# Softmax sums moved from TensorE to VectorE, with a new order of all engines' bodies, in a fused decoder layer

**Profiler page.** One profiled execution on the slowest core, in us unless ns is written; L12 is line 12 of the kernel. 1 busy time (PEld: TensorE's weight loads), 2 busy tenths in 40 slices (PEclk: granted clock), 3 DMA queues, 4 the chain that ended last, 5 costly groups with the idle time before them and its releaser, 6 DMA issues. The chain is left out here.

```text
span 613.8 us, 19913 instructions
## 1 busy us (share of the span) xinstructions
PE 560.6 (91%) x5736; PEld 506.4 (83%) x5736; DVE 458.1 (75%) x2111; ACT 377.3 (61%) x993; POOL 327.9 (53%) x560
## 2 busy tenths in 40 slices
PE   4589999999999999999999999519999999999992
PEld 3478888788888888888888887418999999999991
DVE  3267888888988988988898987414787687687782
ACT  1147777777877887887887887414635545545530
POOL 2134465666766766765766676430335535536534
PEclk9679999999999999999999999658999999999996
DMA  7865766565556547547556535522687887888820
GB/s 206 223 180 131 200 193 186 158 170 167 151 153 187 156 133 194 163 135 196 161 139 183 149 103 181 176 78 86 180 269 209 270 255 210 262 252 206 292 73 22
DMA packets 90392, 108.03 MB, mean 176 GB/s; under 512 B 14110, under 2 KB 78419, under 8 KB 90350
## 3 DMA queue, kind: packets, MB, share of 16 engines
q1 hardware_dynamic: 82832, 99.32, 56.2%
q0 software_dynamic: 4096, 5.81, 3.2%
q10 hardware_dynamic: 3422, 2.39, 1.4%
HBM read 81.97 MB, written 26.32 MB: 176 GB/s over the span
## 5 line engine op out<-in xcount | busy, mean ns | idle before, releaser
L1544 POOL TENSOR_TENSOR space<-space,mx 100x400 f32<-100x400 f32 x128 | 108.6, 856 | 86.1 <-DVE mx L1167 85.5
L1167 DVE CUSTOM_DVE_ANT_0 space<-bank,cst 100x100 f32<-100x100 f32 x512 | 102.2, 256 | 10.3 <-issue 5.4
L814 PE MATMUL bank<-bxT,w 128*128 128x200 f32 x512 | 92.2, 340 | 2.1 <-ACT bxT L849 2.1
L814 PEld LDWEIGHTS bank<-bxT,w 128*128 128x128 f32 x512 | 88.9, 195 | 2.6 <-ACT bxT L849 2.6
L836 PE MATMUL bank<-w2h,hh 128*100 128x256 f32 x256 | 72.9, 285 | 0.1
L892 ACT ACTIVATE space<-space 100x400 f32<-100x400 f32 x128 | 68.6, 537 | 7.0 <-POOL space L1544 6.9
L836 PE MATMUL bank<-w2h,hl 128*100 128x256 f32 x256 | 71.9, 281 | 0.0
L836 PE MATMUL bank<-w2l,hh 128*100 128x256 f32 x256 | 71.8, 280 | 0.0
L849 ACT ACTIVATE pT<-bank 100x400 f32<-100x400 f32 x128 | 64.3, 503 | 6.0 <-PE bank L612 5.7
L598 PE MATMUL bank<-cst,space 100*100 100x100 f32 x512 | 65.7, 251 | 0.7 <-ACT space L892 0.7
L1527 POOL TENSOR_TENSOR rs<-ve,half 100x1 f32<-100x1 f32 x96 | 53.7, 559 | 17.1 <-ACT x L916 10.0
(11 more groups left out here) (148 smaller groups left out, 1486.4 us busy)
## 6 DMA issues: line engine op xcount, KB each, us to landing
w<-in_w SPq DMA_DIRECT2D x32, 1024.0 KB, 8.3
cT<-in_ctxT SPq DMA_DIRECT2D x32, 361.0 KB, 4.2
keys_d<-khl SPq DMA_DIRECT2D x64, 100.0 KB, 2.5
kM<-keys_d SPq DMA_DIRECT2D x64, 100.0 KB, 2.7
queries_d<-qhl SPq DMA_DIRECT2D x60, 100.0 KB, 2.0
qS<-queries_d SPq DMA_DIRECT2D x30, 200.0 KB, 3.1
slots<-empty SPq DMA_DIRECT2D x5, 650.0 KB, 4.4
space<-slots SPq DMA_DIRECT2D x16, 203.1 KB
```

The lines of the kernel that those rows point to most:

```text
L814: i = mm(psH[q][:, (j % 2) * CAP:(j % 2 + 1) * CAP], w1[:, r, c, j * P:(j + 1) * P], bxT[:, r, c, :], start=c == 0, stop=c == DC - 1)
L1167: i = dve.tensor_tensor_reduce(sc[:, h, :], psS[g % 2][0:S, j * S:(j + 1) * S], dec, 1.0, -3.0e38, ALU.mult, ALU.max, mx[:, h:h + 1])
L1544: pool.tensor_tensor(quad, quad, mx[:, g * HQ:(g + 1) * HQ].rearrange("p (h o) -> p h o", o=1).broadcast_to([S, HQ, S]), ALU.subtract).the ...
```

**Old kernel.**

| what | us |
|---|---|
| median of 3 runs (613.64 to 614.88) | 614.32 |
| the profiled execution, its own time | 615.59 |
| its span in the profile | 613.8 |
| PE busy in the span | 560.6 (91%) |
| DVE busy | 458.1 (75%) |
| ACT busy | 377.3 (61%) |
| POOL busy | 327.9 (53%) |
| mean granted TensorE clock | 0.953 |

**Reference program.**

```python
# self attention, 16 heads of 16, keys and values through a latent of 64
latent = (x @ W_k + x @ W_v) @ W_down_kv
scores = (x @ W_q)_h @ (latent @ W_up_k)_h.T / sqrt(256) * decay
x = layernorm(x + concat_h(softmax(scores) @ (latent @ W_up_v)_h) @ W_o)
# cross attention, one head of 64, over 361 context rows, masked
x = layernorm(x + softmax(mask(q @ k.T / 8)) @ v @ Wo.T + bo)
# 16 experts, top 1, at most 200 tokens each, hidden width 1024
score = softmax(x @ Wg + bg); gate, idx = max(score), argmax(score)
y = relu(buf[e] @ W1[e] + b1[e]) @ W2[e] + b2[e]
x = layernorm(x + where(keep, y * gate, 0))
```

**Change tried.**

- `weigh` drops the products with `onesS`. VectorE sums the exponents of four heads at a time (`denominators`), inverts 16 sums a token (`inverse_sums`), ScalarE spreads the inverses to 16 columns a head (`spread_sums`), TensorE turns them into a free part of the same bank (`turn_sums`), ScalarE copies them out (`put_sums`), and VectorE multiplies by the copy (`weighted`).
- The bodies of all five engines stand in a new order, with other banks; ScalarE's and VectorE's pipelines are one turn deeper (6 for 5).
- Expert 1's weights are loaded after the first routed rows are read back, not in turn 19.
- `keep_busy(n)` issues n products whose result nobody reads: 3 and 14 at the start, 7 in the last two turns, 10 and 6 ahead of the first expert.
- At the end VectorE takes the last expert's second sum ahead of the first scaling, and GpSimd takes both roots earlier among its four indirect stores; each root has a tile of its own.

```diff
                 if isinstance(u, int) and 2 <= u < 2 + N_EMPTY:
                     empty_slots(u - 2)
+                place_queries(b(-3))
                 place_keys(b(-3))
+                load_xN(b(-5))
                 write_queries(p(-1))
+                store(b(-11))
+                load_xT(p(0))
                 load_cT(b(-5))
-                if isinstance(u, int) and u in (18, 19):
-                    load_expert(u - 18)
+                if isinstance(u, int) and u == 18:
+                    load_expert(0)
                 load_xN(b(-4))
                 store(b(-10))
-                load_xT(p(0))
                 write_keys(p(-1))
-                load_xN(b(-3))
                 place_queries(b(-2))
                 load_cT(b(-4))
                 place_keys(b(-2))
-                place_queries(b(-1))
-                store(b(-9))
...
                 load_bz(r, r)
+            load_expert(1)
...
+            def keep_busy(n):
+
+                for _ in range(n):
+                    mm(psT[1][:, 0:D], wq[:, 0, 0:P], wq[:, 1, :], start=True, stop=True)
...
-                for k in range(2):
-                    for j in range(HQ):
-                        rows = slice(j * STRIP, (j + 1) * STRIP)
-                        cols = slice((k * DC + g // 2) * S, (k * DC + g // 2 + 1) * S)
-                        of = vS[:, b.par, g * HQ + j, :] if k == 0 else onesS[:, g % 2, :]
-                        i = mm(psO[rows, cols], of, pT[:, g, j, :], start=g == k == 0, stop=g == Q - 1 and k == 1,
-                               tile_position=(0, j * STRIP))
+                for j in range(HQ):
+                    rows = slice(j * STRIP, (j + 1) * STRIP)
+                    i = mm(psO[rows, (g // 2) * S:(g // 2 + 1) * S], vS[:, b.par, g * HQ + j, :], pT[:, g, j, :],
+                           start=g == 0, stop=g == Q - 1, tile_position=(0, j * STRIP))
                 i.then_inc(s_PV, 1)
+
+            def turn_sums(b):
+
+                if not b.live:
+                    return
+                ready(pe, (e_inv, b), (e_invT, b.back(1)))
+                for c in range(DC):
+                    i = pe.transpose(psI[:, c * S:(c + 1) * S], inv[:, c, :], ident[0:S, 0:S])
+                i.then_inc(s_inv, 1)
 
...
                 b, p = functools.partial(Batch, u), functools.partial(Pair, u)
-                context_values(b(-7), M0, (e_qh, b(-7)))
-                turn(b(-5), 2)
-                scores(b(-4), 0)
-                scores(b(-4), 1)
-                cross_scores(b(-7), M1, (d_lg, b(-10)), (e_x1T, b(-7)))
-                context(b(-6), M0, (e_vh, b(-7)), (d_ql, p(-1)))
-                cross_out(b(-8), M2, (d_z1, b(-6)), (e_o, b(-8)))
...
+                weigh_cross(b(-8), M1, (d_pose, p(-6)), (e_v, b(-4)))
+                cross_query(b(-7), M0, (e_x1T, b(-7)))
+                values(b(-3), M2, (d_lg, b(-10)), (d_z1, b(-6)))
+                latent(p(-1), M1, (e_o, b(-8)), (e_v, b(-4)))
                 weigh(b(-5), 0)
                 weigh(b(-5), 1)
                 weigh(b(-5), 2)
                 weigh(b(-5), 3)
...
+                cross_scores(b(-7), M0, (e_qh, b(-7)))
+                turn(b(-4), 0)
+                keys(p(-1), M1, (d_lat, p(-1)))
                 scores(b(-3), 0)
...
                 turn(b(-4), 1)
...
+                cross_out(b(-8), M2, (e_v, b(-3)), (d_lg, b(-10)))
+                turn_sums(b(-5))
                 scores(b(-3), 1)
+                context_values(b(-7), M0, (d_B, b(-7)))
                 turn(b(-4), 2)
...
+                context(b(-6), M1, (d_kl, p(-1)), (e_o, b(-8)))
+                if isinstance(u, int) and u == B // 2 + 4:
+                    keep_busy(1)
+                turn_x2(b(-9), M0, (e_vh, b(-7)), (e_x2T, b(-10)))
+                out_proj(b(-5), M2, (d_z2, b(-8)), (e_v, b(-3)))
...
                 weigh(b(-4), 0)
                 weigh(b(-4), 1)
                 weigh(b(-4), 2)
                 weigh(b(-4), 3)
...
+                cross_scores(b(-6), M0, (e_o, b(-7)))
+                context_values(b(-6), M2, (e_qh, b(-6)))
+                cross_out(b(-7), M1, (d_lg, b(-9)), (d_ql, p(0)))
+                turn_sums(b(-4))
                 turn(b(-3), 0)
...
                 turn(b(-3), 1)
...
+                if isinstance(u, int) and u == B // 2 + 3:
+                    keep_busy(2)
+                turn_x2(b(-8), M0, (d_B, b(-6)), (e_o, b(-7)))
+                context(b(-5), M2, (e_vh, b(-6)))
+                values(b(-2), M1, (d_z2, b(-7)), (d_ql, p(0)))
+                if isinstance(u, int) and u == 1:
+                    keep_busy(14)
+                scores(b(-2), 0)
+                turn(b(-3), 2)
+                turn_cross(b(-6), M0, (e_x2T, b(-8)), (d_B, b(-6)))
+                scores(b(-2), 1)
+                out_proj(b(-4), M2, (e_kv, b(-5)), (e_v, b(-3)))
+                if isinstance(u, int) and u == B // 2 + 4:
+                    keep_busy(2)
+                places(p(-5), M1, (e_v, b(-2)), (d_z2, b(-7)), (d_lg, b(-9)))
+                scores(b(-2), 2)
+                turn(b(-3), 3)
+                turn_x1(b(-5), M0, (e_BT, b(-6)))
+                scores(b(-2), 3)
+                if isinstance(u, int) and u == B // 2 + 3:
+                    keep_busy(1)
+                logits(b(-8), M2, (d_z1, b(-4)), (e_kv, b(-5)), (d_z2, b(-8)))
 
             turns(pe, body, 5)
...
+            keep_busy(10)
+            for i in range(2):
+                pe.wait_ge(o_row[i], 16 * (B // 2))
+            keep_busy(6)
             rows_in(0, 16)
...
             def exponents(b, g):
                 if not b.live:
                     return
-                ready(act, (p_sub, b, Q, g + 1), (s_PT, b.back(1), Q, g + 1))
+                ready(act, (p_sub, b, Q, g + 1), (s_PT, b.back(1), Q, g + 1), (d_sum, b.back(1), Q, g + 1))
                 act.activation(pr[:, g * HQ:(g + 1) * HQ, :], sc[:, g * HQ:(g + 1) * HQ, :], ACT.Exp).then_inc(e_exp, 1)
+
+            def spread_sums(b):
+                if not b.live:
+                    return
+                ready(act, (d_inv, b), (s_inv, b.back(1)))
+                for c in range(DC):
+                    heads = inv16[:, c * 2 * HQ:(c + 1) * 2 * HQ].rearrange("s (o j x) -> s j o x", o=2, x=1)
+                    i = copy(inv[:, c, :].rearrange("s (j o d) -> s j o d", j=HQ, o=2), heads.broadcast_to([S, HQ, 2, HD]))
+                i.then_inc(e_inv, 1)
+
+            def put_sums(b):
+                if not b.live:
+                    return
+                ready(act, (s_inv, b), (d_aT, b.back(1)))
+                copy(invT[:, :], psI).then_inc(e_invT, 1)
 
...
-            def sums(b):
-                if not b.live:
-                    return
-                ready(dve, (s_PV, b, Q))
-                dve.reciprocal(rec[:, :], psO[:, DC * S:2 * DC * S]).then_inc(d_rec, 1)
+            def denominators(b, g):
+                if not b.live:
+                    return
+                ready(dve, (e_exp, b, Q, g + 1))
+                if g == 0:
+                    ready(dve, (d_inv, b.back(1)))
+                dve.tensor_reduce(den16[:, g * HQ:(g + 1) * HQ], pr[:, g * HQ:(g + 1) * HQ, :], AX_X, ALU.add).then_inc(d_sum, 1)
+
+            def inverse_sums(b):
+                if not b.live:
+                    return
+                ready(dve, (d_sum, b, Q), (e_inv, b.back(1)))
+                dve.reciprocal(inv16[:, :], den16[:, :]).then_inc(d_inv, 1)
 
             def weighted(b):
                 if not b.live:
                     return
-                ready(dve, (d_rec, b), (s_wo, b.back(1)))
-                dve.tensor_tensor(aT[:, :, :].rearrange("p c q -> p (c q)"), psO[:, 0:DC * S], rec[:, :], ALU.mult).then_inc(d_aT, 1)
+                ready(dve, (e_invT, b), (s_PV, b, Q), (s_wo, b.back(1)))
+                dve.tensor_tensor(aT[:, :, :].rearrange("p c q -> p (c q)"), psO[:, 0:DC * S], invT[:, :], ALU.mult).then_inc(d_aT, 1)
 
...
+
+            def spread_last(i):
                 dve.wait_ge(d_zf, 2 * E - 1 + i)
                 dve.bn_stats(stf[:, i, :], zL[:, i, :]).then_inc(d_stf, 1)
                 dve.wait_ge(d_stf, 2 * E - 1 + i)
...
                 dve.wait_ge(o_yo[0][i], 16 * (E // 2 - 1))
                 dve.tensor_scalar(yo[:, 0, i, :], zf[:, i, :], mvf[:, i, 0:1], rsf[:, i:i + 1],
                                   ALU.subtract, ALU.mult).then_inc(d_yo, 1)
+                if i == 0:
+                    spread_last(0)
+            sum_last(1)
+            spread_last(1)
             scale_last(0)
-            sum_last(1)
             scale_last(1)
...
                 pool.wait_ge(d_tok, E - 1)
-                root(0)
                 pool.wait_ge(d_yo, 1)
                 rows_out(0, 0)
+                root(0)
                 pool.wait_ge(d_yo, 2)
                 rows_out(0, 1)
+                root(1)
                 pool.wait_ge(d_pre, 3)
                 pool.wait_ge(d_yo, 3)
                 rows_out(1, 0)
```

(179 more changed lines are left out.)

104 lines of the change are left out of this document (22 added, 82 removed).

**After the run.** Change in run time: -1.5%.

| | before | after |
|---|---|---|
| median, us | 614.60 (613.64 to 615.20, 4 runs) | 605.38 (604.21 to 605.91, 4 runs) |
| ratio, 95% interval | | 0.9849 (0.9822 to 0.9876) |
| span of the profiled execution, us | 613.8 | 604.0 |
| mean granted clock | 0.953 | 0.969 |

What follows compares the result with a forecast made beforehand. TensorE bounds the attention stage before the change, VectorE becomes fuller after it. Gains of 3 us (stage), 3.5 (first expert, drain and start) and 2 (tail) sum to 8.5 us less: 606 us, range 596 to 617.

Steps and rivals of the forecast that it cites:

- The net of 0.5 us a batch on TensorE: Attention stage: ones-products leaving free about 0.7 us, two transposes cost 0.17; 16 us less over 32 batches if nothing else binds.
- VectorE becomes the fuller engine, and the stage gains about 3 us: Attention stage: VectorE rises 1.05 to 11.05 us a batch, against TensorE's 10.9, limiting the gain to 0 to 0.15 a batch.
- The rival, that the longer chain can't be packed: Attention stage: VectorE and the longer chain make a batch 11.75 us instead of 11.4, giving 620 us; slower had chance 0.18.
- Perhaps 1 us more from the drain and the start: Outside the steady attention stage: perhaps 1 us gained from the drain and from the start.
- The 2.5 us of the first expert: First expert's 32 products, 8.48 us at a low clock: products issued while rows are awaited should give back 2.5 us.
- The tail: Second root, moved ahead of two row stores with its sum before the first scaling, can start about 2 us sooner.

**Why the predicted time was right, and its largest term wrong.**

The forecast was 606 us in a range of 596 to 617; it took 605.38 us. That is close by luck, as errors cancel. The main cause of the gain is that TensorE, which sets most of the pace of the attention stage, was freed of the ones-products: with products of the same shape with zeros added to the changed kernel, and nothing else, the kernel took 624.38 us (one run), 19.0 us more, and a turn of two batches 22.21 us instead of 21.10 us. Before the change a turn took 22.27 us. The zeros give back 14.1 of the 18.9 us that fourteen turns had gained, and most of the other 4.8 us lie in the first five of these turns, where no run shows their cause.

- **The net of 0.5 us a batch on TensorE, 16 us in all if nothing else binds, was about right.** The removed products cost 0.69 us a batch by the starts of their rows. The turn fell by 1.17 us, 0.58 us a batch. The Trainium skill (TensorE: Matmul & The Clock Gate, Part 3: Packing small matmuls) says that products on separate strips of the array run concurrently. The trace agrees: a row of 8 passes over 100 columns on 32-column strips shows 0.35 us and the next row starts after 0.17 us, while 4 passes over 100 columns that are not on strips (the cross query's) take 0.45 us from their start to the next one's (327.06 to 327.51 us before the change).
- **"VectorE becomes the fuller engine, and the stage gains about 3 us" is the step that failed.** The stage gained 18.9 us over fourteen turns. With VectorE's sums taken over half of the columns, 1.67 us less a turn for VectorE, a turn fell only by 0.22 us, from 21.10 to 20.88 us, while 1.38 us more a turn for TensorE made it 1.11 us longer: TensorE sets most of the turn. VectorE does run at 48.49 of 50 us, 97%, and that this could hardly be reached was the argument; it is reached, with hardly a wait. Its load was also over-sized. The window gives 44.06 / 50 x 11.14 = 9.8 us a batch before and 48.49 / 50 x 10.55 = 10.2 us after, 0.4 us more and not 1.05 us. The forecast had added whole durations, and these it had about right (559 ns a sum, 1.06 us more a batch). But durations overlap on VectorE too: from 131 to 331 us before the change they add up to about 13.4 us a batch, where 9.7 us are busy. With 200 of its 400 columns a sum shows 350 ns and not 559, about 1 ns a column, so some 0.4 us of a sum is columns and part of the rest overlaps with its neighbours. A batch took 11.14 us before and not the forecast's 11.4, which came from a count of 11 whole turns in 250 us (22.27 us a turn make 11.2).
- **The rival, that the longer chain can't be packed, did not come true in the steady turns.** Where TensorE waited long was at both ends.
- **"Perhaps 1 us more from the drain and the start" had the wrong sign.** At the start 8.0 us were lost, at the end of the turns 3.7 us. From the start to the last `places` products the stage gained 5.0 us in all, where the forecast had 3 and 1: the size is near, for other reasons. The 3 and 14 idle products at the start held the first scores back from 25.86 to 31.80 us. Without them the second pair's latent product started 5.5 of the 8.0 us sooner and the kernel took 600.53 us, 4.9 us less; what the rest of the late start comes from is not placed. In the last turns ScalarE waited 3.36 us to copy a row into a buffer that the scatter before it still held, the cross query's copy stood behind it, and TensorE idled 3.12 us. With the copy moved behind the query's that idle time fell to 0.15 us and the last turns were 2.8 us shorter, 1.9 us of which reached the experts; the kernel took 602.50 us, and its interval overlaps with the changed kernel's a little. The 3.7 us are counted from the start of the last full turn, with the product's new place in the body taken out. What of them is the clock stays open: its mean over the last turns was 0.91 before, 0.86 after and 0.89 with the copy moved, and without the idle products at the start, with the same code in the last turns, it was 0.83 and they took 1.8 us more.
- **The 2.5 us of the first expert came, but the idle products paid for only part of them.** Its 32 passes took 5.68 us for 8.48 us, at a granted clock of 1.00 for 0.66. Without the idle products at the end they took 7.27 us, and the kernel 605.98 us, no difference: the last turns were 1.4 us shorter in that trace, which is less than they vary by. Where the other 1.2 us came from no run shows.
- **The tail gained 0.7 us, not 2.** The forecast had the second root moved ahead of two of the three stores before it; the change moves it ahead of one. Taking the last sum ahead of the first scaling gave little or nothing, as it waited for TensorE in both kernels (0.17 and 1.10 us). The second root stood 2.68 us behind the last sum and not 3.65 us. But four stores of about 1.3 us each with their gap remain, and now two of them stand behind that root, so the last one started 4.93 us after the sum where it was 5.58 us.

The sum of the forecast, 3 + 3.5 + 2 = 8.5 us, thus stands against 18.9 in the turns, 2.8 at the first expert, 1.2 between the last turns and the experts, 0.8 from there to the end, less 8.0 by the late start and 5.8 after the last latent product, in all 9.8 us of the span (rounded terms).

What the new orders alone are worth stays open. With the sums back on TensorE in the new orders the kernel took 637.53 us and a turn 23.40 us, so by themselves they don't explain the gain; but TensorE then waited 0.86 us a turn behind a reciprocal for which that order has no place. The products with zeros leave the new way of the sums in and add the old load, and the turn is 22.21 us against 22.27 us: the four transposes that a turn has more were at least paid for. The later load of expert 1's weights was not tried by itself.

**What to carry to other kernels.**

An engine at 97% need not be the one that sets the pace: change the load of each candidate by a known amount, up or down, and see whose change moves the turn. Price an instruction in a full queue by the distance between starts, not by its duration, on every engine and not only on TensorE. And look at the first and last turns apart from the steady ones: here 18.9 us gained in the turns left the stage as 5.0, in large part because idle products meant to keep the clock up stood ahead of the critical scores, and in a smaller one because a copy that waits for a transfer stood ahead of one that TensorE needed.

**What was not expected of the hardware.**

A reciprocal costs VectorE far more a column than a sum: 1405 ns for 200 columns (on 128 partitions, out of a bank) and 230 ns for 16 (on 100 partitions), so about 6.4 ns a column if the difference is put down to the columns alone, while sums over 400 and 200 columns take 559 and 350 ns, 1.0 ns a column. The Trainium skill (VectorE: DVE Perf Modes, First, the fixed hardware budget) says that the reciprocal is an iterative divide with a repeat count of 8; the 6.4 ns for 1.0 ns of the traces go with that. It is in the main why four sums and a reciprocal of 16 columns cost VectorE only 0.4 us a batch more, by the window's busy time, than the one reciprocal of 200 columns that they replace.

Running at half the granted clock cost less than idle products ahead of the work, issued to avoid it. The latent product took 1.53 us at a granted clock of 0.50 and 0.84 us at 1.00, yet the start without idle products reached it 5.5 us sooner.
